# The linear layer's first half is projected during the Silu layer's second group

**Profiler page.** How to read it: one execution, slowest core, us unless ns; L and a number is a source line. 1 busy time by engine, 2 the same in 40 slices (tenths; PEclk the granted TensorE clock), 3 DMA queues, 4 the chain that set the end, 5 groups by cost and what they waited for, 6 DMA issues and landing times.

```text
span 953.8 us, 11291 instructions; the slowest of 8 cores (946.6 to 953.8 us)
## 1 busy us (share of the span) xinstructions
PE 804.8 (84%) x3930; PEld 413.8 (43%) x3930; DVE 585.2 (61%) x1715; ACT 309.9 (32%) x530; POOL 332.9 (35%) x230
## 2 busy tenths in 40 slices
PE   6889686677869989899999998488899989999863
PEld 3456355555657434344433333243344334344432
DVE  1776689999995663743243335787678433532367
ACT  2343621111110011013343335734456644233323
POOL 0013488888896671832500000000000014434113
PEclk9999989988989999999999998689999999999786
DMA  8102300000000500003000001602700000000200
GB/s 257 32 1 69 125 1 1 1 1 1 1 1 1 190 1 0 1 1 114 1 0 1 0 1 43 114 3 36 205 3 2 1 1 1 0 1 0 89 0 6
DMA packets 15884, 31.14 MB, mean 33 GB/s; under 512 B 4323, under 2 KB 12756, under 8 KB 14420
## 3 DMA queue, kind: packets, MB, share of 16 engines
q1 hardware_dynamic: 15828, 30.42, 11.6%
HBM read 28.52 MB, written 1.70 MB: 32 GB/s over the span
## 4 chain that ended last, share of the span: by engine, by line
PE 57%; DVE 25%; issue 7%; POOL 4%; ACT 3%; DMA 2%; SPq 1%; POOLq 0%; DVEq 0%; ACTq 0%
PE banks L1435 7%; PE banks L1447 6%; DVE work L883 4%; PE banks L2171 4%; DVE late_weights L2018 3%; PE banks L2215 3%; PE banks L2172 3%; DVE work L921 3%; PE banks L1830 3%; PE banks L1806 3%; PE banks L1784 2%; PE banks L615 2%; DVE work L914 2%; PE banks L1318 2%; PE banks L629 2%
## 5 line engine op out<-in xcount | busy, mean ns | idle before, releaser
L236 POOL TENSOR_TENSOR rstd<-variance_eps,constants 128x4 f32<-128x4 f32 (+1 forms) x17 | 16.9, 994 | 382.9 <-DVE variance_eps L220 382.7
L987 POOL TENSOR_TENSOR work<-work 128x1024 f32<-128x1024 f32 x64 | 142.7, 2259 | 7.9 <-ACT work L808 6.7
L2018 DVE TENSOR_REDUCE late_weights<-banks 128x1 f32<-128x512 f32 (+3 forms) x192 | 95.9, 550 | 24.8 <-PE banks L1786 16.6
L1888 ACT ACTIVATE work<-banks 128x1024 f32<-128x1024 f32 (+3 forms) x96 | 74.0, 811 | 70.5 <-PE banks L1808 51.7
L1519 DVE TENSOR_TENSOR work<-work,banks 128x512 f32<-128x512 f32 x60 | 41.1, 687 | 82.3 <-ACT work L1493 82.3
L883 DVE SCALAR_TENSOR_TENSOR work<-banks,work 128x1024 f32<-128x1024 f32 x64 | 76.8, 1211 | 14.9 <-PE banks L694 14.5
L694 PE MATMUL banks<-work 128*128 128x512 bf16 x128 | 41.3, 407 | 45.6 <-DVE work L883 44.8
L629 PE MATMUL banks<-constants,work 128*128 128x128 f32 x512 | 73.7, 292 | 4.1 <-DVE expert_weights L897 4.0
L629 PEld LDWEIGHTS banks<-constants,work 128*128 128x128 f32 x512 | 65.3, 152 | 20.3 <-issue 11.4
L1493 ACT ACTIVATE work<-banks,expert_weights 128x512 f32<-128x512 f32 x68 | 46.5, 687 | 84.8 <-PE banks L1435 84.8
L1435 PE MATMUL banks<-xT,expert_weights 128*128 128x512 f32 x136 | 73.5, 624 | 0.6 <-ACT work L1493 0.6
(11 more groups left out here) (322 smaller groups left out, 1485.0 us busy)
## 6 DMA issues: line engine op xcount, KB each, us to landing
expert_weights<-in_e_w SPq DMA_DIRECT2D x2, 2176.0 KB
late_weights<-in_t_tw SPq DMA_DIRECT2D x1, 2048.0 KB, 7.6
work<-split_q SPq DMA_DIRECT2D x32, 64.0 KB
expert_weights<-in_t_tw SPq DMA_DIRECT2D x1, 2048.0 KB, 9.6
work<-split_k SPq DMA_DIRECT2D x8, 192.0 KB
expert_weights<-in_e_wg SPq DMA_DIRECT2D x1, 1152.0 KB, 7.6
expert_weights<-in_e_wu SPq DMA_DIRECT2D x1, 1152.0 KB, 9.9
expert_weights<-in_e_wd SPq DMA_DIRECT2D x1, 1152.0 KB, 11.0
```

What stands on the lines that cost most here:

```text
L987: pool.tensor_tensor(out=e, in0=bc(fx[:, h, :], 2, PKEYS), in1=bc(ed[:, PH + h, :], 1, PKEYS), op=ALU.mult).then_inc(net["p_pairs"], 1)
L1888: act.activation(self.e[:, n % 2, 2 * pair:2 * pair + 2, lo:GW], net.pairs[2 + pair][:, :].rearrange("p (q t) -> p q t", q=2)[:, :, lo:GW] ...
L2018: dve.reduce_max(self.m[:, r, 2 * it + half, h:h + 1], bank[:, 0:width], AX.X).then_inc(net["f_unit_read"], 1)
```

**Timings so far.**

| what | us |
|---|---|
| time, median of 3 runs | 958.75 (956.34 to 959.33) |
| the profiled execution's own time | 955.56 |
| its span (slowest core, core 1) | 953.8 |
| TensorE busy | 804.8 (84%) |
| VectorE busy | 585.2 (61%) |
| ScalarE busy | 309.9 (32%) |
| GpSimd busy | 332.9 (35%) |
| mean granted TensorE clock, core 1 | 0.938 |

**Task.**

```python
# sixth: Silu experts, D = 256, 8 routed (top 2) and one shared
g = silu(einsum('th,ehd->etd', xt, Wg)); u = einsum('th,ehd->etd', xt, Wu)
out_all = einsum('etd,edh->eth', g * u, Wd)
out = sum(gathered * topk_w[..., None], axis=1) + silu(x @ Sg) * (x @ Su) @ Sd
# seventh: linear attention, 16 heads of 8
qkv = (x @ qkv_w + qkv_b).reshape(b, n, 3, H, D)
q = q / max(sqrt(sum(q*q, -1)), 1e-12)      # k likewise
kv = einsum('bhnd,bhne->bhde', k, v)
out = einsum('bhnd,bhde->bhne', q, kv).reshape(b, n, c) @ proj_w + proj_b
```

**Modification.** Inside the Silu layer's second group, after the matmuls of chunks 8, 9, 11 and 12, TensorE computes bias and projection of one tile of the linear layer's first half, alternately in banks 2 and 3. ScalarE copies each tile out one step later and squares each pair; VectorE sums the squares after chunks 12 and 15. The bias of the second half now stands ahead of the Silu layer's last matmul down, in banks 4 to 7. In the linear layer itself the first half's roots come before the last layernorm's copy, its scaling after that layernorm's apply, and for the second half both sums come ahead of both scalings. The linear layer's buffers move behind those of the Silu layer (`a.at = 8192`).

```diff
--- before.py
+++ after.py
@@ -2203,6 +2203,8 @@
                     net.norm_pe_back(pe, n - 1)
                 d = c - self.LAG
                 j = C2 * g + d
+                if g and c == C2 + 1:
+                    net.linear.bias_pe(pe)
                 if d >= 0:
                     if d == 0:
                         pe.wait_ge(net["y_ready"], n - 1)
@@ -2221,6 +2223,8 @@
                     self.gates.pe_logits(pe, g + 1, xT, self.wr[:, 0:E2], None)
                 if g + 1 < NG and c == self.TURN:
                     self.gates.pe_turn(pe, g + 1)
+                if g and c in net.linear.EARLY_PE:
+                    net.linear.early_pe(pe, net.linear.EARLY_PE.index(c))
             pe.matmul(bank[g % 2], net.zeros[0:1, 0:P], net.zeros[0:1, :], start=False, stop=True) \
               .then_inc(net["out_ready"], 1)
 
@@ -2255,6 +2259,8 @@
                 if i >= 2:
                     act.wait_ge(net["e2_prod"], i - 1)
                 act.activation(self.s[:, i % 2, :], net.bank[4 + 2 * (i % 2)], ACT.Silu).then_inc(net["e2_silu"], 1)
+                if g and c - 1 in net.linear.EARLY_PE:
+                    net.linear.early_act(act, net.linear.EARLY_PE.index(c - 1))
 
     def dve(self, dve, ch):
 
@@ -2273,6 +2279,8 @@
                     dve.wait_ge(net["e2_down"], i - 2)
                 dve.tensor_tensor(out=self.h[:, i % 3, :], in0=self.s[:, i % 2, :], in1=net.bank[5 + 2 * (i % 2)],
                                   op=ALU.mult).then_inc(net["e2_prod"], 1)
+                if g and c in net.linear.EARLY_SUMS:
+                    net.linear.sums_dve(dve, ch, net.linear.EARLY_SUMS.index(c))
                 if c == self.NORM_STATS:
                     net.norm_dve_stats(dve, ch, LN[5] + g - 1)
                 if c == self.NORM_APPLY:
@@ -2309,6 +2317,7 @@
 
     PAIR = 2
     PAIRS = GT // PAIR
+    EARLY_PE, EARLY_SUMS = (8, 9, 11, 12), (12, 15)
 
     def __init__(self, net):
         self.net = net
@@ -2319,6 +2328,7 @@
         self.bp = w.take(1)
         self.blocks = w.take(P)
         a = Arena(net.work)
+        a.at = 8192
         self.qkv = a.take(NT, 3 * P)
         self.sq = a.take(2, self.PAIR * 2 * P)
         self.squares = a.take(NG * self.PAIRS, self.PAIR * 32)
@@ -2329,20 +2339,35 @@
         self.oT = a.take(2, GW)
         self.yT = a.take(GW)
 
-    def bias_pe(self, pe, g):
-
-        net = self.net
+    def early_pe(self, pe, k):
+
+        net = self.net
+        if k == 0:
+            pe.wait_ge(net["w6_loaded"], 16 * 5)
+            net.group_start(pe, 6, 0)
+        if k >= 2:
+            pe.wait_ge(net["u_copied"], k - 1)
+        out = net.bank[2 + k % 2][:, 0:3 * P]
+        pe.matmul(out, net.ones[0:1, :], self.b[0:1, :], start=True, stop=False)
+        pe.matmul(out, net.xT[0][:, k * P:(k + 1) * P], self.w, start=False, stop=True).then_inc(net["u_qkv"], 1)
+
+    def early_act(self, act, k):
+
+        self.copy_act(act, k, 2 + k % 2)
+
+    def bias_pe(self, pe):
+
+        net = self.net
+        pe.wait_ge(net["e2_prod"], C2 * NG)
         for k in range(GT):
-            if g:
-                pe.wait_ge(net["u_copied"], GT * (g - 1) + k + 1)
             pe.matmul(net.bank[4 + k][:, 0:3 * P], net.ones[0:1, :], self.b[0:1, :], start=True, stop=False)
 
-    def project_pe(self, pe, g):
-
-        net = self.net
-        net.group_start(pe, 6, g)
+    def project_pe(self, pe):
+
+        net = self.net
+        net.group_start(pe, 6, 1)
         for k in range(GT):
-            t = g * GT + k
+            t = GT + k
             pe.matmul(net.bank[4 + k][:, 0:3 * P], net.xT[0][:, t * P:(t + 1) * P], self.w, start=False, stop=True) \
               .then_inc(net["u_qkv"], 1)
 
@@ -2350,13 +2375,9 @@
 
         net, bank = self.net, self.net.bank
         n = LN[6]
-        pe.wait_ge(net["w6_loaded"], 16 * 5)
-        self.bias_pe(pe, 0)
-        self.project_pe(pe, 0)
         net.norm_pe_back(pe, n - 1)
-        self.bias_pe(pe, 1)
         net.norm_pe_forth(pe, n - 1)
-        self.project_pe(pe, 1)
+        self.project_pe(pe)
         for g in range(NG):
             self.turn_pe(pe, g)
         pe.wait_ge(net["u_masked"], 1)
@@ -2398,18 +2419,13 @@
 
         net = self.net
         net.layer_start(act, 6)
-        for g in range(NG):
-            for k in range(GT):
-                t = g * GT + k
-                act.wait_ge(net["u_qkv"], t + 1)
-                act.activation(self.qkv[:, t, :], net.bank[4 + k][:, 0:3 * P], ACT.Copy).then_inc(net["u_copied"], 1)
-                if k % self.PAIR == self.PAIR - 1:
-                    self.square_act(act, t // self.PAIR)
-                    if t > self.PAIR:
-                        self.root_act(act, t // self.PAIR - 1)
-            if g == 0:
-                net.norm_act(act, LN[6] - 1)
-        self.root_act(act, NG * self.PAIRS - 1)
+        for pair in range(self.PAIRS):
+            self.root_act(act, pair)
+        net.norm_act(act, LN[6] - 1)
+        for k in range(GT):
+            self.copy_act(act, GT + k, 4 + k)
+        for pair in range(self.PAIRS, NG * self.PAIRS):
+            self.root_act(act, pair)
         for g in range(NG):
             act.wait_ge(net["u_qT"], g + 1)
             act.activation(self.qT[:, g * GW:(g + 1) * GW], net.bank[2 + g % 2], ACT.Copy) \
@@ -2419,6 +2435,14 @@
             act.activation(self.oT[:, g % 2, :], net.bank[4 + g % 2], ACT.Copy).then_inc(net["u_oT_copied"], 1)
         for g in range(NG):
             net.norm_act(act, LN[6] + g)
+
+    def copy_act(self, act, t, bank):
+
+        net = self.net
+        act.wait_ge(net["u_qkv"], t + 1)
+        act.activation(self.qkv[:, t, :], net.bank[bank][:, 0:3 * P], ACT.Copy).then_inc(net["u_copied"], 1)
+        if t % self.PAIR == self.PAIR - 1:
+            self.square_act(act, t // self.PAIR)
 
     def square_act(self, act, pair):
 
@@ -2470,11 +2494,12 @@
         dve.wait_ge(net["w6_loaded"], 16 * 5)
         net.norm_dve_y(dve, n - 1)
         net.norm_dve_stats(dve, ch, n - 1)
-        self.sums_dve(dve, ch, 0)
         net.norm_dve_apply(dve, n - 1)
-        for pair in range(NG * self.PAIRS):
-            if pair + 1 < NG * self.PAIRS:
-                self.sums_dve(dve, ch, pair + 1)
+        for pair in range(self.PAIRS):
+            self.unit_dve(dve, ch, pair)
+        for pair in range(self.PAIRS, NG * self.PAIRS):
+            self.sums_dve(dve, ch, pair)
+        for pair in range(self.PAIRS, NG * self.PAIRS):
             self.unit_dve(dve, ch, pair)
         dve.wait_ge(net["u_kv"], 1)
         dve.tensor_tensor(out=self.kv, in0=net.bank[1][:, 0:P], in1=self.blocks, op=ALU.mult) \
```

**Forecast.** TensorE was taken as the bound: 8.70 us removed, 5.1, 1.3 and 1.0 given back, about 1.0 saved at VectorE's scaling, about 2.3 us less. Taken as 1.9 for a possible clock drop: 956.9 us, range 954.3 to 959.8.

**Effect.** The kernel needs nearly the same time, 0.39% more.

The changed kernel takes 963.3 us in the median, the kernel before 958.47 us in the runs made beside it; the ratio is 1.0039, with a 95% interval from 1.0024 to 1.0055. It is slower, by about 3.7 us of 958.5. The ratio leaves out executions in which part of the chip ran at a lower clock than usual; the medians count every execution. The profiled execution took 962.13 us; its cores' spans lie between 950.9 and 960.3 us, with core 3 the slowest.

A forecast was written before the change was run, and what follows sets the result against it.

The forecast's parts named there:

- 5.1 us in all: Silu layer's second group: 16 added passes of 384 columns for four early tiles, 0.32 us each, on a never idle TensorE.
- hides about half: Ahead of the last matmul down: TensorE's 1.26 us wait for GpSimd hides half of 2.6 us bias, leaving 1.3 us.
- 8.70 us removed ahead of the last layernorm: After the last sum: 3.56 us of bias and 5.14 us of projection on TensorE leave the chain before the transposes.
- the sum y: After the Silu layer: y, hidden before, comes onto the path with 0.69 us and handovers, 1.0 us together.
- VectorE's scaling of the second pair: In the linear layer: it leaves the chain, fitting into the wait for the second half; about 1.0 of 1.8 us counts.
- ScalarE's copies and squares and VectorE's sums: Inside the Silu layer's second group: off the path, since ScalarE and VectorE idle there; no cost.
- The danger named: One-row bias passes bring half clock into the group; about 7 us of it costs 3.5 us, giving 960.3 us.
- +6.4 in the group: Silu layer's second group: 5.1 us for the early tiles and 1.3 us left of the second half's bias.
- -7.7 ahead of the statistics: Before the last layernorm's statistics: 8.70 us of bias and projection removed, less 1.0 us for y coming onto the path.

**Why the prediction was wrong.**

The forecast was 956.9 us, 1.9 us less than the kernel before; the kernel came out slower, by a ratio of 1.0039. The terms were the right ones, but three were mis-sized, all to the same side, and a fourth was missing, so that the direction was wrong. The figures in us below are means of the eight cores, one profiled execution of each kernel, unless one core is named.

**The main cause.** The change moves work to a place where TensorE never idles, and there it costs more than leaving its old place gives back. The Silu layer's second group, from the zeros that close the first group to those that close the second, grew from 52.60 to 61.79 us, by 9.2 us (6.7 of the four early tiles, 2.3 of the second half's bias, 0.2 of the clock, all below); ahead of the layernorm's first statistics only 5.8 us came off, and 0.7 us later at the scaling. With the four early tiles' matmuls left out the group fell to 55.23 us and the time to 956.48 us, a ratio of 0.9981 to the kernel before. With the second half's bias alone put back into the layernorm the group fell to 59.32 us and the time to 959.62 us, a ratio of 1.0011 (0.9993 to 1.0029), not told apart from the kernel before.

**Wrong: "5.1 us in all" for the four early tiles.** The forecast took 0.32 us for each of their 16 passes; they cost 6.7 us. The estimate of 0.32 us for a pass of 384 columns was right for passes among others with 128 rows: when the one-row bias was replaced by a second 128-row matmul of the same columns, a tile took 1.30 us in the chain. With the one-row bias it took 1.68 us. TensorE's weight loads began 0.24 us after the end of the load before as long as the rows stayed at 128, and 0.55 or 0.76 us after it when they changed from 128 to 1 or back; that puts them behind the running matmul and not beneath it. The row to read was in the trace before: the first matmul after a 48-row one stood in the chain with 1.05 us, the others of its kind with 0.86. The Trainium skill, "TensorE: Matmul & The Clock Gate", "Part 3: Packing small matmuls — row/col tiling", "The mechanism", says that a weight load overlaps running matmuls only when the row group differs, though a few lines before it also names loads into the background weight buffer. With the first as it stands the trace does not agree: 128-row loads were hidden behind 128-row matmuls, and loads after a change between 128 rows and 1 were not.

**Wrong: the wait for GpSimd "hides about half" of the second half's bias, "so 1.3 us are left".** The forecast put that bias, 2.6 us, into TensorE's wait ahead of the last matmul down. 2.3 us were left, 2.5 with the clock. I took the 1.26 us of the GpSimd piece in the chain for TensorE's wait. The chain is followed back to the releaser, and TensorE was still at earlier matmuls during most of that piece; the timeline of the kernel before gives the wait itself, in brackets behind the matmul that waited (start us, us, engine, operation, idle time before):

```profile
881.98 1.88 PE L2215 MATMUL banks<-work,expert_weights 128*128 128x512 f32 x4
884.32 1.12 PE L2215 MATMUL banks<-work,expert_weights 128*128 128x512 f32 x2 [0.46 <-POOL work L2298]
```

Only 0.46 us could be hidden under. The bias took 2.77 us, and 2.77 - 0.46 is 2.3 us; putting it back into the layernorm gave back 2.25 us on the five cores where the clock stayed full in the group.

**Wrong: 8.70 us removed ahead of the last layernorm, 7.7 us net of the sum y that comes onto the path.** The net saving was 5.8 us. The 8.70 us are those of core 1, the slowest of the profiled execution, which did most of this work at half the clock. Core 0 of the same execution did it at the full clock, in 5.36 us (chain: start us, us, what):

```profile
884.77 2.58 PE banks L2338 x8
887.36 2.78 PE banks L2346 x8
```

The stretch from the zeros to the statistics took 6.2 us on two cores, 7.9 us on two and 9.6 us on four, and 2.5 us with the change. So the change saved 7.1 us on four cores and 3.7 on two. Even the 7.1 us fall short of 7.7, for the transposes behind, 0.45 us at the full clock before, took 1.07 us at half the clock after. Moving work out of the half clock saves nearly twice as much on one core as on another, and which core is the slowest is not decided there: the slowest core of the profiled execution was core 1 before and core 3 after.

**Missing: what the clock does after the Silu layer.** The sum left the rest of the kernel as it was. The part after the linear layer's output projection grew by 1.5 us, for it takes about 31.7 or 34.7 us on a core, 31.7 on five of eight before and on one of eight after. The first matmuls of the task layer show the difference. Two cores of the kernel after, core 1 (31.5 us) and then core 3 (34.6 us): duration min/median/max in ns, first and last start in us:

```profile
L2575 PE MATMUL banks<-xT,late_weights x4: 592/620/1061, 924.7 to 926.5; 128*128 128x512 f32 x4
```

```profile
L2575 PE MATMUL banks<-xT,late_weights x4: 1061/1061/1061, 931.1 to 933.7; 128*128 128x512 f32 x4
```

With TensorE kept busy with 128-row matmuls from the end of the Silu layer to the second projection, everything after the Silu layer took 57.49 us in place of 59.78, and the clock in the layernorm stayed at 1.00 of 2.4 GHz where it had been 0.50; the transposes took 0.67 us in place of 1.07. The Trainium skill's page just named, "Part 1: The HAM clock gate (the "warmup" mystery)", "What's actually happening", has it that half rate is the default and activity lifts it; the layernorm's two clocks, 0.50 with TensorE busy for 1.52 of 6 us and 1.00 with it busy for 4.83 of 6 us, agree. The one-row bias put back into the layernorm did not bring it about: 60.37 us. So part of the loss is the clock, but it is the smaller one: with the clock back the kernel still took 960.0 us, a ratio of 1.0014 (0.9999 to 1.0028). Why the last part falls to the half clock on more cores when the work ahead of it is moved is not settled; the shorter length stood on one core of eight with the bias put back, on none with 128 rows in place of the early tiles' one-row bias, on three with TensorE kept busy and on one without the early matmuls.

**Right, in the main.** VectorE's scaling of the second pair left the chain: 0.7 us less (1.1 on core 3 against core 1), where 1.0 was forecast. ScalarE's copies and squares and VectorE's sums cost nothing inside the group. The danger named, that the one-row passes pull the clock down inside the group, did not come at the early tiles, over which the clock stayed at 1.00 on every core. It came, small, at the second half's bias: on three of eight cores (0, 5 and 6) the clock fell to half 0.2 to 2.3 us ahead of the closing zeros. The last matmul down, core 3 and then core 5 (start us, us, engine, operation):

```profile
898.05 1.13 PE L2217 MATMUL banks<-work,expert_weights 128*128 128x512 f32 x2
```

```profile
891.37 2.08 PE L2217 MATMUL banks<-work,expert_weights 128*128 128x512 f32 x2
```

The forecast priced such a stretch, some 7 us at half the clock, at 3.5 us; inside the group it lasted at most 2.3 us and added 0.2 us to the mean, 1.05 us on core 5. With that bias in the layernorm, or with 128-row matmuls in its place, the clock fell on no core before the zeros.

**The sum.** Forecast: +6.4 in the group, -7.7 ahead of the statistics, -1.0 at the scaling, -2.3 us. Measured: +9.2, -5.8, -0.7 and +1.6 in all the rest, +4.2 us in the profiled executions; the timed runs give +3.7 us.

**What to carry to other kernels.**

Work that is moved forward to an engine without idle time is not hidden, it is only paid earlier; look first for a place where that engine waits (here the layernorm, in which TensorE was busy for 1.52 of 6 us; no run shows what the early tiles would have cost there). A matmul of one row between matmuls of 128 rows cost more than its columns, since the loads around it were not hidden: here 1.68 us a tile and not 1.30. When a stretch is read from one core, look at the others before its length goes into a sum.

**What the runs showed of the hardware that was not expected.**

- A change between 128 rows and 1 laid weight loads bare: 0.38 us for a one-row bias and the projection behind it, and 1.05 us in place of 0.86 for a pair of passes behind the eight bias passes. Other lines of the same traces bound this. Matmuls of 96 rows behind 128 (L1806 to L1784, 512 columns, bf16) start 0.22 us after them, as 128 behind 128 do (L1806). With 128 rows throughout but 64 output rows and then 128 (L1134 to L1088, 512 columns, fp32) the step grows from 0.43 to 0.52 us. So it is not every change of rows, and not rows alone.
- Behind the eight one-row passes the clock fell to half between 2.3 us ahead of the closing zeros and 1.5 us behind them; with 128-row passes in their place, and TensorE kept busy after the zeros, not before 7.0 us behind.
- The same instructions ran at different clocks on cores of one execution: bias and projection of the first half took 5.36 us on core 0 and 8.70 us on core 1.
- The part after the output projection takes one of two lengths, about 31.7 or 34.7 us, with the clock: its mean granted clock was 0.72 to 0.77 on the cores with the short one and 0.60 to 0.65 on the others. Its matmuls of 512 columns took 592 ns or 1061 ns.
